# Expert results added to token rows by scattering transfers, with the choice of experts partly moved into the attention loop

**Trace summary.** How to read it: one execution, slowest core, us unless ns; L and a number is a source line. 1 busy time by engine, 2 the same in 40 slices (tenths; PEclk the granted TensorE clock), 3 DMA queues, 4 the chain that set the end, 5 groups by cost and what they waited for, 6 DMA issues and landing times. The chain is left out here.

```text
span 4485.1 us, 77233 instructions
## 1 busy us (share of the span) xinstructions
PE 3463.7 (77%) x31129; PEld 2505.9 (56%) x31170; DVE 2556.4 (57%) x3681; ACT 1686.0 (38%) x3064; POOL 607.0 (14%) x371
## 2 busy tenths in 40 slices
PE   0887731149564999999999999959982399999990
PEld 0333311136324777777777777735552399899880
DVE  8679878879872455554555555537764133333325
ACT  2222379978321333333333333312220133333322
POOL 0000000000000222223222223220102300000005
PEclk9998865555686999999999999969996699999995
DMA  3400132323032011100011000022101422222217
GB/s 145 164 1 1 35 93 77 92 71 101 23 122 93 20 32 46 31 28 28 28 32 49 29 28 28 10 56 43 39 29 46 165 88 79 79 93 79 79 43 261
DMA packets 143861, 289.63 MB, mean 65 GB/s; under 512 B 43960, under 2 KB 43960, under 8 KB 139472
## 3 DMA queue, kind: packets, MB, share of 16 engines
q1 hardware_dynamic: 134608, 258.69, 18.4%
q0 software_dynamic: 8960, 26.58, 1.7%
HBM read 172.42 MB, written 100.93 MB: 61 GB/s over the span
## 5 line engine op out<-in xcount | busy, mean ns | idle before, releaser
L1568 DVE TENSOR_REDUCE arena<-psum 112x4 f32<-112x1504 f32 x256 | 440.3, 1720 | 323.2 <-PE psum L1389 322.7
L1303 POOL TENSOR_TENSOR arena<-arena 125x896 f32<-125x896 f32 x192 | 404.2, 2105 | 1139.5 <-ACT arena L1533 1139.5
L1533 ACT ACTIVATE arena<-psum 125x1792 f32<-125x1792 f32 x192 | 320.2, 1668 | 313.4 <-PE psum L1403 313.4
L779 ACT ACTIVATE arena<-arena,scales 112x224 bf16<-112x224 int8 x512 | 286.0, 559 | 36.1 <-DVEq L764 36.0
L694 PE MATMUL psum<-arena 64*112 64x224 bf16 x512 | 63.7, 401 | 276.2 <-DVEq L763 261.7
L2431 DVE TENSOR_TENSOR gelu_T_rest<-arena,gelu_T_high 128x384 fp32r<-128x384 f32 (+1 forms) x192 | 104.6, 547 | 269.5 <-ACT gelu_T_high L2394 269.5
L2309 PE MATMUL psum<-tokens_T_high,w_high 128*128 128x384 f32 (+1 forms) x768 | 255.2, 332 | 1.7 <-DVE tokens_T_rest L2423 1.6
L2311 PE MATMUL psum<-tokens_T_high,w_rest 128*128 128x384 f32 (+1 forms) x768 | 254.4, 331 | 0.0
L2310 PE MATMUL psum<-tokens_T_rest,w_high 128*128 128x384 f32 (+1 forms) x768 | 254.2, 331 | 0.0
L1558 DVE SCALAR_TENSOR_TENSOR k_T_rest<-psum,arena,k_T_high 128x376 fp32r<-128x376 f32 x128 | 77.9, 609 | 288.5 <-ACT k_T_high L1514 288.5
L1310 PE MATMUL psum<-Wv_high,ctx_T_high 128*125 128x256 f32 x768 | 231.4, 301 | 0.0
(11 more groups left out here) (352 smaller groups left out, 8645.0 us busy)
## 6 DMA issues: line engine op xcount, KB each, us to landing
arena<-L_ffn_moe_w SPq DMA_DIRECT2D x16, 2048.0 KB, 11.0
arena<-ctx SPq DMA_DIRECT2D x16, 1500.0 KB
rows_by_slot<-arena SPq DMA_DIRECT2D x1, 17920.0 KB, 51.0
arena<-x SPq DMA_DIRECT2D x14, 1024.0 KB, 13.5
arena<-arena SPq DMA_DIRECT2D x16, 896.0 KB
arena<-x_after_attn SPq DMA_DIRECT2D x32, 448.0 KB, 15.1
dots_ints<-arena SPq DMA_DIRECT2D x16, 784.0 KB, 4.8
arena<-dots_ints SPq DMA_DIRECT2D x16, 784.0 KB, 5.8
```

What stands on the lines that cost most here:

```text
L779: last = S.activation(junk[:, hg % 2, j, :], d8[:, u, h, (j % 2) * NS:(j % 2 + 1) * NS], ACT.Exp, bias=col("lowest")[0:HALF], scale=col("m ...
L1303: G.tensor_tensor(pair2[:, t, :, :], prob[:, t, :, 0:NS], prob[:, t, :, NS:2 * NS], ALU.add).then_inc(paired, 1)
L1533: S.activation(prob[:, t, :, :], score_psum(MC, 2 * NS), ACT.Exp, scale=SCALE2).then_inc(exp_done, 1)
L1568: return V.tensor_reduce(rmx[:, i // 2, i % 2, :], score_psum(HALF, HC), axis=AX.X, op=ALU.max).then_inc(r_free, 1)
```

**Timings so far.**

| what | value |
|---|---|
| time, median of 3 runs | 4483.69 us (4483.24 to 4485.51) |
| profiled execution: its own time | 4486.9 us |
| profiled execution: span | 4485.1 us |
| busy TensorE matmul (PE) | 3463.7 us, 77% |
| busy VectorE (DVE) | 2556.4 us, 57% |
| busy ScalarE (ACT) | 1686.0 us, 38% |
| busy GpSimd (POOL) | 607.0 us, 14% |
| DMA, mean over the span | 65 GB/s |
| DMA, last of 40 equal slices (112.1 us each) | 261 GB/s |

**Computes.**

```python
h1 = hidden_states + proj
x = _layer_norm(h1, ln2_weight, ln2_bias).reshape(-1, H)
logits = x @ router_weight
top_p, top_i = jax.lax.top_k(jax.nn.softmax(logits, axis=-1), K)      # K = 2
top_p = top_p / jnp.sum(top_p, axis=-1, keepdims=True)
exp_idx, exp_p = top_i.reshape(-1), top_p.reshape(-1)
...
valid = within < cap                       # within: rank of the choice in its expert
dst = jnp.where(valid, sorted_exp * cap + within, T)
padded_tokens = jnp.zeros((T, H), x.dtype).at[dst].set(x[order // K], mode='drop')
...
fc1 = jax.nn.gelu(jnp.einsum('ech,ehf->ecf', xt, moe_w1))
fc2 = jnp.einsum('ecf,efh->ech', fc1, moe_w2).reshape(T, H)
moe_out = jnp.zeros((N, H), hidden_states.dtype).at[padded_tid].add(fc2 * padded_probs[:, None])
return h1 + moe_out.reshape(S, B, H)
...
x = _layernorm(x + _L0_ffn_ref(x, ...), axis=-1)
```

**Patch.** The searches for a token's two largest logits run inside the attention loop, two groups behind, with the last two groups after it. The running counts over 28 tiles, 27 dependent additions, become five additions with a doubling distance. Each row that is scattered to the experts is 8 elements longer: it carries the number of its token plus one, its two experts and their shares. In the expert stage VectorE reads these, finds the share of the row for this expert and the row of the base table to add to (a spare row for an empty slot), and multiplies the share in when it takes the result from PSUM. GpSimd then adds each tile of results to the base rows in HBM by an indirect transfer that accumulates; the transfers of a block wait for those of the block before. The final stage loads the base rows and normalises them; its gathers and multiply-adds are gone.

```diff
+BT = 3
+ROW = D + 8
...
-        xs_d = scratch("rows_by_slot", (SLOTS, D))
+        xs_d = scratch("rows_by_slot", (SLOTS, ROW))
+        base_d = scratch("x_plus_h1_rows", (T + BT * P, D))
...
-                    sp.dma_start(xs_d.rearrange("(p a) d -> p a d", p=P), zeros[:, :].unsqueeze(1).broadcast_to([P, SLOTS // P, D])).then_inc(zeroed, 16)
-                    sp.wait_ge(zeroed, 16)
+                    sp.dma_start(xs_d.rearrange("(p a) d -> p a d", p=P), zeros[:, :].unsqueeze(1).broadcast_to([P, SLOTS // P, ROW])).then_inc(zeroed, 16)
+                    sp.dma_start(base_d[T:T + BT * P, :].rearrange("(t p) d -> p t d", p=P),
+                                 zeros[:, 0:D].unsqueeze(1).broadcast_to([P, BT, D])).then_inc(zeroed, 16)
+                    sp.wait_ge(zeroed, 32)
...
-        y_d = scratch("expert_rows", (SLOTS, D))
-        base_d = scratch("x_plus_h1_rows", (T, D))
+        base_rows = base_d[0:T, :].rearrange("(p g) d -> p g d", p=P)
-        slot_r = sb("slots_to_read", [P, TT, 2], I32, L3)
+        expert_no = sb("expert_number", [P, 1], F32, L3)
+        spare_row = sb("row_of_empty_slot_plus_one", [P, BT], F32, L3)
...
-        h1 = sb("h1", [P, TT, D], F32, L3a, "high")
+        h1_row = sb("h1_then_token_experts_shares", [P, TT, ROW], F32, L3a, "high")
+        h1, about = h1_row[:, :, 0:D], h1_row[:, :, D:ROW]
...
+                    def two_largest(g):
+                        dve.wait_ge(l_moved, g + 1)
+                        tiles = range(g * LG, (g + 1) * LG)
+                        for t in tiles:
+                            done = V.max(m8[:, t % LG, :], logit[:, t, :])
+                        ch.link(done)
+                        for t in tiles:
+                            done = V.max_index(i8[:, t % LG, :], m8[:, t % LG, :], logit[:, t, :])
+                        ch.link(done)
+                        V.tensor_copy(top[:, g * LG:(g + 1) * LG, :], m8[:, :, 0:2])
+                        ch.link(V.tensor_copy(arg[:, g * LG:(g + 1) * LG, :], i8[:, :, 0:2]))
...
+                        if g >= 2:
+                            two_largest(g - 2)
                         residual(g)
...
+                    for g in (NG3 - 2, NG3 - 1):
+                        two_largest(g)
...
-            before = sb("chosen_in_tiles_before", [P, TT, E], F32, st)
+            FRONT = 16
+            sums_a, sums_b = (sb(f"chosen_in_tiles_up_to_{n}", [P, FRONT + TT, E], F32, st) for n in "ab")
+            before = sums_b[:, FRONT:, :]
...
+                    G.iota(tok[:, :], [[1, TT]], base=1, channel_multiplier=TT, allow_small_or_imprecise_dtypes=True).then_inc(ids_done, 1)
+                    G.iota(spare_row[:, :], [[P, BT]], base=T + 1, channel_multiplier=1, allow_small_or_imprecise_dtypes=True)
+                    G.memset(expert_no[:, :], 0.0)
...
                             pool.indirect_dma_start(out=xs_d[:, :], out_offset=bass.IndirectOffsetOnAxis(ap=slot_w[:, g, k:k + 1], axis=0),
-                                                    in_=h1[:, g, :], in_offset=None, bounds_check=SLOTS - 1,
+                                                    in_=h1_row[:, g, :], in_offset=None, bounds_check=SLOTS - 1,
                                                     oob_is_err=False).then_inc(tp, 16)
...
-                    with dve.Fori(0, TT // LG) as i:
-                        ch = Chain(dve, chain_top, i * 4)
-                        ch.link(V.tensor_copy(l8[:, :, :], logit[:, bass.ts(i, LG), :]))
-                        fence(dve)
-                        for q in range(LG):
-                            done = V.max(m8[:, q, :], l8[:, q, :])
-                        ch.link(done)
-                        fence(dve)
-                        for q in range(LG):
-                            done = V.max_index(i8[:, q, :], m8[:, q, :], l8[:, q, :])
-                        ch.link(done)
-                        fence(dve)
-                        V.tensor_copy(top[:, bass.ts(i, LG), :], m8[:, :, 0:2])
-                        ch.link(V.tensor_copy(arg[:, bass.ts(i, LG), :], i8[:, :, 0:2]))
                     ch = Chain(dve, chs)
                     V.tensor_tensor(e2[:, 0, :], top[:, :, 1], top[:, :, 0], ALU.subtract).then_inc(diff, 1)
-                    dve.wait_ge(ids_done, 1)
+                    dve.wait_ge(ids_done, 2)
+                    ch.link(V.memset(about[:, :, 5:8], 0.0))
+                    ch.link(V.tensor_copy(about[:, :, 0], tok[:, :]))
+                    ch.link(V.tensor_copy(about[:, :, 1:3], arg[:, :, :]))
                     ch.link(V.tensor_tensor(onehot[:, :, :], arg[:, :, :].rearrange("p g k -> p (g k)").unsqueeze(2).broadcast_to([P, 2 * TT, E]),
                                             e_id[:, :].unsqueeze(1).broadcast_to([P, 2 * TT, E]), ALU.is_equal))
                     oh = onehot[:, :, :].rearrange("p (g k) e -> p g k e", k=2)
                     ch.link(V.tensor_tensor(count[:, :, :], oh[:, :, 0, :], oh[:, :, 1, :], ALU.add))
-                    ch.link(V.memset(before[:, 0, :], 0.0))
-                    for g in range(1, TT):
-                        ch.link(V.tensor_tensor(before[:, g, :], before[:, g - 1, :], count[:, g - 1, :], ALU.add))
+                    V.memset(sums_a[:, 0:FRONT + 1, :], 0.0)
+                    V.memset(sums_b[:, 0:FRONT, :], 0.0)
+                    ch.link(V.tensor_copy(sums_a[:, FRONT + 1:, :], count[:, 0:TT - 1, :]))
+                    from_, to = sums_a, sums_b
+                    for back in (1, 2, 4, 8, 16):
+                        ch.link(V.tensor_tensor(to[:, FRONT:, :], from_[:, FRONT:, :], from_[:, FRONT - back:FRONT + TT - back, :], ALU.add))
+                        from_, to = to, from_
+                    assert from_ is sums_b
...
-                    ch.link(V.tensor_copy(slot_r[:, :, :].rearrange("p g k -> p (g k)"), r2[:, 0, :]))
...
-                    dve.sem_inc(written, 1)
-
                     dve.wait_ge(exp2_done, 1)
                     ch.link(V.tensor_scalar(e2[:, 0, :], e2[:, 1, :], 1.0, None, ALU.add))
                     ch.link(V.reciprocal(share[:, :, 0], e2[:, 0, :]))
                     ch.link(V.tensor_tensor(share[:, :, 1], share[:, :, 0], e2[:, 1, :], ALU.mult))
-                    V.tensor_tensor(share[:, :, :].rearrange("p g k -> p (g k)"), share[:, :, :].rearrange("p g k -> p (g k)"), r2[:, 1, :], ALU.mult)
+                    ch.link(V.tensor_copy(about[:, :, 3:5], share[:, :, :]))
+                    dve.sem_inc(written, 1)
...
-        xg = sb("token_rows", [P, 2, BT, D], F32, L4)
+        xg = sb("token_rows", [P, 2, BT, ROW], F32, L4)
+        chosen = sb("shares_of_this_expert", [P, 2, BT, 2], F32, L4)
+        weight = sb("share_of_row", [P, 2, BT], F32, L4)
+        spare = sb("spare_row_if_empty", [P, 2, BT], F32, L4)
+        row_to = sb("row_to_add_to", [P, 2, BT], I32, L4)
...
                     sp.wait_ge(t_mm, b * BT + BT)
+                    sp.wait_ge(about_read, b * BT + BT)
...
-                    sp.wait_ge(y_moved, b * BT + (BT + 2))
-                    fence(sp)
-                    whole, rest = rows_of(y_d, e, q)
-                    sp.dma_start(whole, yr[:, u, 0:BT - 1, :]).then_inc(stored[u], 16)
-                    sp.dma_start(rest, yr[0:tile_rows(q, BT - 1), u, BT - 1, :]).then_inc(stored[u], 16)
                 loop4(sp, first, body)
+
+            @block.gpsimd
+            def _(pool):
+                for b in range(NBK):
+                    q, u = b % BLOCKS, b % 2
+                    if b >= 1:
+                        pool.wait_ge(stored[1 - u], 16 * BT * ((b + 1) // 2))
+                        pool.sem_inc(added, BT)
+                    for t in range(BT):
+                        n = tile_rows(q, t)
+                        pool.wait_ge(y_moved, b * BT + (t + 1 + 2))
+                        pool.indirect_dma_start(out=base_d[:, :], out_offset=bass.IndirectOffsetOnAxis(ap=row_to[0:n, u, t:t + 1], axis=0),
+                                                in_=yr[0:n, u, t, :], in_offset=None, bounds_check=T + BT * P - 1, oob_is_err=True,
+                                                compute_op=ALU.add).then_inc(stored[u], 16)
                 for s in stored:
-                    sp.wait_ge(s, 16 * NBK + 32)
+                    pool.wait_ge(s, 8 * BT * NBK)
...
+                def about_rows(q, b, u):
+
+                    ch = Chain(dve, dch, b * 8)
+                    dve.wait_ge(added, b * BT + BT)
+                    whole = (slice(0, P), slice(0, BT)), (slice(0, 1), slice(0, 1))
+                    last = (slice(0, P), slice(0, BT - 1)), (slice(0, LAST), slice(BT - 1, BT))
+                    for n, t in (last if q == BLOCKS - 1 else whole):
+                        of = xg[n, u, t, D:ROW]
+                        ch.link(V.scalar_tensor_tensor(chosen[n, u, t, :], of[:, :, 1:3], expert_no[n, 0:1], of[:, :, 3:5], ALU.is_equal, ALU.mult))
```

(77 more changed lines are left out.)

**Outcome.** New time over old: 0.9833, so faster.

The changed kernel takes 4409.4 us in the median (4408.9 to 4416.68) against 4484.6 us before (four runs of each): a ratio of 0.9833, with a 95% interval of 0.9817 to 0.9848, about 75 us (68 to 82) or 1.7% saved. Its profiled execution has a span of 4407.9 us, 77.2 us less than that of before.

A forecast was written before the change was run, and what follows sets the result against it. The prediction took TensorE to bound the expert stage and transfers the final stage; 16 us (selection) + 51 (final stage) - 5 (last accumulating scatter) = 62 us saved, so 4422 us, range 4395 to 4455.

The forecast's parts named there:

- Selection, 16 us forecast: Between attention and experts: searches fall into VectorE's waits for TensorE except the last group's, 27 dependent additions go; 16 us saved.
- Expert stage, nothing forecast: Bound by TensorE; share instructions and 72 scatters lie beside it, each scatter having most of a 35 us block to land.
- strongest other side: Expert stage: three accumulating scatters take over 20 us, 6 us stall in each of 24 blocks, 4566 us; slower given 0.05.
- The end of the expert stage, 5 us lost by forecast: Last copy to final stage: gap is 6.5 us with a plain store; 5 us added for an accumulating one.
- Final stage, 51 us forecast: From first gather to end: gathers and multiply-adds go, transfers bound the rest; 113 us become 62, so 51 saved.
- 14.7 MB are left, 56 us at that rate: Final stage: of close to 29 MB moved at 261 GB/s, 14.7 MB remain, taking 56 us at 261 GB/s.
- the forecast kept 10.6: End of the final stage: 10.6 us of output behind the last normalisation, taken to stay as before.

**Why the prediction was right, and where its size was off.**

The main cause of the measured 75 us is the final stage, which gathered, added and normalised before and only loads and normalises now. It shrank from 113.9 to 53.2 us in the profiled executions, by 60.8 us. 40.3 of these lie in the six groups behind the first: there GpSimd's gathers and VectorE's work, with the adding of their rows, ran side by side at about the same pace, and the change took both the gathers and the adding away. 24.7 us lie in the first group, where the base rows shared full transfers with 16 gathers; with the gathers alone left out of the kernel before, that group was done 19.8 us earlier. Behind the last group 4.2 us are lost, because the output takes longer to drain.

The forecast was 62 us saved: 16 in the selection of experts, 51 in the final stage, 5 lost while the last accumulating transfer lands. Direction and place were right; one term was too small.

- Selection, 16 us forecast: the stretch from the end of the attention loop to the first scattering transfer fell by 16.9 us. The searches cost nothing inside the loop, whose last five steps take 250.1 us with and without them. With the old selection put back into the changed kernel, that stretch grew by 18.4 us and the kernel took 4433.6 us. It was then 1.5 us longer than before, and that is what the new row format costs: the shares and the copies into the rows must now be ready before the scatter.
- Expert stage, nothing forecast: from the first scattering transfer to the last expert result it took 915.8 us before and 915.3 after. The forecast's strongest other side was that three accumulating transfers of a block might take over 20 us and stall each block. Each lands 4.8 us after issue in the median and 6.2 at most, and the three of a block are issued within 4 to 11 us. The rows of 2080 bytes didn't slow the scatter either: one transfer is issued every 1.28 us in both traces.
- The end of the expert stage, 5 us lost by forecast: 4.8 us. The forecast gave no working for its 5 us, so that they fit so well is luck.
- Final stage, 51 us forecast, 60.8 measured. The step that failed is the size of what is left: "14.7 MB are left, 56 us at that rate", with 62 us taken in the end, where the stage took 53.2. It divides bytes by 261 GB/s as if that were the rate of the transfers. It was an average over a stage that three things held in turn: full transfers (387 GB/s) for 27 us while base rows and the first gathers came in, then GpSimd and VectorE for 56 us at 253 GB/s, then the output. The new stage moves its 14.7 MB at about 276 GB/s on average. That transfers fill it, as the forecast had it, agrees with the trace (below); that the old stage's average came so near to the new one's is luck, since other things held the old stage.

That bytes didn't set the old stage as a whole is shown: with every gather half as long the kernel before took 4480.3 us, and its final stage 108.1 us, 5.8 us less, 4.7 of them in the first group. At 261 GB/s the bytes left out would have been worth 28 us. The pairing is shown too. Without the gathers the stage took 87.7 us; the six groups behind the first took 56.8 us instead of 63.1, paced by VectorE, and the rest of the 26 us came from the first group, which no longer waited behind 16 gathers. Without the multiply-adds the stage took 102.9 us; the same six groups took 55.6 us, paced by the gathers. Either removal alone gives 6 or 8 us in these groups, and both together, in the changed kernel, give 40: 22.8 us are left, 3.8 us a group.

What bounds the stage after the change can be read, but no run tested it. VectorE never waits after the first base rows have come, until its work ends at 4388. Then 20 us of output are left; ScalarE's last normalisation ends at 4393.1, 14.8 us before the end, where the forecast kept 10.6. The output leaves at about 225 GB/s and ends last, so the transfers are the likely bound; fewer or larger output transfers would test it. Windows of the changed kernel (stretch, length, busy time of PE, PEld, DVE, ACT and POOL with counts, TensorE's clock, DMA share, GB/s) show the loads first, joined by the output when the first group is normalised at 4370.6, and at last output alone:

```profile
4358.00:4374.00 16.00, 0.00 (x0) 0.00 (x0) 12.99 (x42) 6.27 (x11) 0.00 (x0) 0.50 1.01 422
4374.00:4388.00 14.00, 0.00 (x0) 0.00 (x0) 13.11 (x56) 11.13 (x18) 0.00 (x0) 0.50 0.94 238
4388.00:4402.00 14.00, 0.00 (x0) 0.00 (x0) 0.19 (x2) 5.10 (x8) 0.00 (x0) 0.50 0.88 224
```

Open is 3.8 us of the profiled difference, which lies ahead of the selection. Four kernels with the same code up to there spread over 9.6 us at that point, so it isn't put down to the change.

**What to carry to other kernels.**

The GB/s figure of a stage is an average over whatever held it, and bytes divided by it don't tell what taking bytes away is worth. Here 261 GB/s stood for 387 where the transfers were full (share 1.00) and 253 where two other engines set the pace (share 0.81), and a quarter of the stage's bytes was worth 5.8 us instead of 28. The share is the part of the time in which the DMA engines were busy. A nearly full share isn't one rate either: the new stage ran at 422 GB/s over 16 us of mostly loads (share 1.01), and at 224 while it only stored (share 0.88).

Where two engines pace a stage at about the same speed, taking the work from one shows little: here 6 or 8 us in six groups, and 40 when both were relieved. Work that waits for a stage's last byte can be done as the results come, if engines and transfers have room: here an add in HBM beside a stage bound by TensorE cost 4.8 us at its end, and the final stage, which had collected the rows afterwards, became 60.8 us shorter.

**What the runs showed of the hardware.**

- The 72 accumulating indirect transfers, of 96 or 128 rows of 2 KB, kept GpSimd for 1.54 us in the median, a gather of 128 rows about 1.00 us. They landed 4.1 to 6.2 us after their issue, 4.8 us in the median; the last two, with few other transfers under way, took 4.4 us in the median. The plain scatters to HBM in the same trace, 128 rows of 2080 bytes each, landed after 2.7 us in the median and 3.0 at most. The Trainium skill, "DMA: Bandwidth & Descriptors", section "Anatomy of one DMA — SWDGE (gpsimd) path", gives 2.0 us plus bytes by 436e3 for a transfer from GpSimd, an estimate of 2.6 us for 256 KB. The plain scatters agree with it; the accumulating transfers took some 2 us more.
- VectorE slows GpSimd's issue of gathers: the last 40 started 1.40 us apart in the kernel before (4402.28 to 4457.07), some of them taking up to 1.50 us, and 1.30 us apart, all at 0.99 to 1.00 us, with the multiply-adds left out (4390.48 to 4441.27). Bytes aren't the reason: with half rows and the multiply-adds kept they started 1.39 us apart, single ones taking up to 1.45 us. The Trainium skill, "SBUF — State Buffer", section "Who interferes with whom", says that a VectorE instruction with two SBUF inputs contends with a GpSimd instruction that reads SBUF. The trace agrees in direction; which port it was, no run here shows.
- Base rows came in at 422 to 428 GB/s with a full DMA share (4358 to 4370, before the first output), by seven transfers of 1 MB; the output, by transfers of 128 KB from 16 partitions each, left at 224 GB/s with a share of 0.88. Whether the shape of the output transfers is the reason wasn't tried.
